# Own rows added by an accumulating gather in rounds 1 and 2 of a graph network

## The edit

In rounds 1 and 2 the own rows are loaded into the ring place that the gather writes, and the gather is issued with an addition as its compute operation, once the load has landed. VectorE's addition (`round_add`) is gone, and the transposes wait for the gather. The load waits until the transposes of the group that held the place four groups earlier are done. In round 1 the load of group 2u+1 is moved from the next unit's start to the end of unit u's list, so that both loads of a unit stand in it; in round 2 the loads keep their places. In the order of VectorE's work in round 2 only the additions are left out.

```diff
@@ -836,11 +836,11 @@
             at = c.g * TILES + j
             return bass.IndirectOffsetOnAxis(ap=edge_i[:, k, at:at + 1], axis=0)
 
-        def gathers(pool, c, to, from_, limit, k, done):
+        def gathers(pool, c, to, from_, limit, k, done, into=ALU.bypass):
             for j in range(TILES):
                 pool.indirect_dma_start(
                     out=to[:, c.s, j, :], out_offset=None, in_=from_, in_offset=index_of(k, c, j),
-                    bounds_check=limit.register, oob_is_err=False).then_inc(done[c.s], 16)
+                    bounds_check=limit.register, oob_is_err=False, compute_op=into).then_inc(done[c.s], 16)
 
         def scatters(pool, c, to, rows, limit, done):
             for j in range(TILES):
@@ -1274,19 +1274,22 @@
 
         def round_gather(pool, c, k, limit):
 
-            taker = "TB" if k < 3 else "w"
-            if (count := due(F[taker], c.n(4))) is not None:
-                pool.wait_ge(F[taker], count)
             to, done = gathered(k)
+            if k < 3:
+                pool.wait_ge(own_in[c.s], due(own_in[c.s], 16 * (c.r + 1)))
+                gathers(pool, c, to, table[k], limit, TAB, done, ALU.add)
+                return
+            if (count := due(F["w"], c.n(4))) is not None:
+                pool.wait_ge(F["w"], count)
             gathers(pool, c, to, table[k], limit, TAB, done)
 
         def load_own(sp, c, k):
 
-            taker = "w" if k < 3 else "mU"
+            taker = "TB" if k < 3 else "mU"
             if (count := due(F[taker], c.n(4))) is not None:
                 sp.wait_ge(F[taker], count)
             if k < 3:
-                sp.dma_start(own_ring[:, c.s, :, :], edge_rows(table[k], c)).then_inc(own_in[c.s], 16)
+                sp.dma_start(gathered(k)[0][:, c.s, :, :], edge_rows(table[k], c)).then_inc(own_in[c.s], 16)
             else:
                 sp.dma_start(flat(own_ring[:, c.s, :, :]), edge_columns(columns["g" if k == 3 else "h"], c))\
                   .then_inc(own_in[c.s], 16)
@@ -1299,13 +1302,6 @@
         def store_columns(sp, c, done, array, from_ring, sent):
             sp.wait_ge(done, due(done, c.n(0)))
             sp.dma_start(edge_columns(array, c), flat(from_ring[:, c.s, :, :])).then_inc(sent[c.s], 16)
-
-        def round_add(dve, c, k):
-            rows, done = gathered(k)
-            dve.wait_ge(done[c.s], due(done[c.s], FOUR * (c.r + 1)))
-            dve.wait_ge(own_in[c.s], due(own_in[c.s], 16 * (c.r + 1)))
-            to = flat(rows[:, c.s, :, :])
-            dve.tensor_tensor(to, to, flat(own_ring[:, c.s, :, :]), ALU.add).then_inc(F["w"], 1)
 
         def round_weigh(dve, c, factor):
             dve.wait_ge(xs_in[c.s], due(xs_in[c.s], FOUR * (c.r + 1)))
@@ -1315,7 +1311,10 @@
                               ALU.mult).then_inc(F["w"], 1)
 
         def round_TB(pe, c, k):
-            pe.wait_ge(F["w"], due(F["w"], c.n(0)))
+            if k < 3:
+                pe.wait_ge(gathered(k)[1][c.s], due(gathered(k)[1][c.s], FOUR * (c.r + 1)))
+            else:
+                pe.wait_ge(F["w"], due(F["w"], c.n(0)))
             if (count := due(F["scan"], c.n(1))) is not None:
                 pe.wait_ge(F["scan"], count)
             transposes(pe, B0, gathered(k)[0][:, c.s, :, :] if k < 3 else e_w[c.s % 2], F["TB"])
@@ -1875,8 +1874,6 @@
                     node_load(sp, c)
                 for c in e.at(1, 0):
                     load_roots(sp, c)
-                for c in e.at(1, 1):
-                    load_own(sp, c, 1)
                 for c in e.at(0, 1):
                     load_segments(sp, c, 0)
                 for c in e.at(2, 1):
@@ -1891,6 +1888,8 @@
                     node_store(sp, c)
                 for c in e.at(0, 0):
                     load_segments(sp, c, 0)
+                for c in e.at(0, 1):
+                    load_own(sp, c, 1)
             run(sp, UNITS[1] // RING, (EDGES[1], NODES[1]), unit)
             all_sent(sp, z_out)
 
@@ -1904,8 +1903,6 @@
                     node_nm(dve, c)
                 for c in n.at(1):
                     node_bn(dve, c)
-                for c in e.at(2, 1):
-                    round_add(dve, c, 1)
                 for c in n.at(4):
                     node_bn2(dve, c)
                 for c in n.at(4):
@@ -1926,8 +1923,6 @@
                     node_ag(dve, c)
                 for c in n.at(6):
                     node_fin(dve, c)
-                for c in e.at(1, 0):
-                    round_add(dve, c, 1)
                 for c in n.at(1):
                     node_rs(dve, c)
                 for c in n.at(4):
@@ -2004,7 +1999,7 @@
             for c in turns():
                 round_gather(pool, c, 1, limit)
 
-        passed(1, 2, EG, "w TB scan mU z1".split(),
+        passed(1, 2, EG, "TB scan mU z1".split(),
                {"xd_in": FOUR, "a_out": ONE, "seg_in": ONE, "root_in": ONE, "z_out": ONE})
 
         def round2_sp(sp):
@@ -2061,17 +2056,13 @@
                 for c in e.at(1, 0):
                     edge_ag2_ready(dve, c)
                 for c in e.at(0, 0):
-                    round_add(dve, c, 2)
+                    round_scan(dve, c, 2)
                 for c in e.at(1, 0):
                     edge_ag2(dve, c)
-                for c in e.at(0, 0):
-                    round_scan(dve, c, 2)
                 for c in e.at(1, 1):
                     round2_xx(dve, c)
                 for c in e.at(1, 0):
                     edge_rec2(dve, c, shift=True)
-                for c in e.at(0, 1):
-                    round_add(dve, c, 2)
                 for c in e.at(1, 1):
                     edge_bn2(dve, c, b_ring[:, c.s, :, :])
             run(dve, UNITS[2] // RING, (EDGES[2], NODES[2]), unit)
@@ -2132,7 +2123,7 @@
             for c in turns():
                 round_gather(pool, c, 2, limit)
 
-        passed(2, 3, EG, "w TB scan mU v xx bn2 ag2 sd2 rec2 shifted nG Tg gT mf feat".split(),
+        passed(2, 3, EG, "TB scan mU v xx bn2 ag2 sd2 rec2 shifted nG Tg gT mf feat".split(),
                {"xs_in": FOUR, "a_out": ONE, "seg_in": ONE, "root_in": ONE, "xd_out": ONE,
                 "b_out": ONE, "c_out": ONE, "d_out": ONE})
```

## What the kernel has to compute

```python
h = jnp.maximum(_layernorm(x, axis=-1), 0.0)
x = x + _L0_gnn_ref(h, edge_index, W1, b1, W2, b2, W3, b3)
h = jnp.maximum(_layernorm(x, axis=-1), 0.0)
x = x + _L1_gnn_ref(h, edge_attr_128, src, dst, edge_weight, ...)

# _L0_gnn_ref: three times, with self loops added to the 25,000 edges
def gcn_conv(x, W, b, src, dst, deg_inv_sqrt):
    h = x @ W
    norm = deg_inv_sqrt[src] * deg_inv_sqrt[dst]
    msgs = h[src] * norm[:, None]
    out = jax.ops.segment_sum(msgs, dst, num_segments=x.shape[0])
    return out + b          # then relu

# _L1_gnn_ref
feat = jax.nn.relu(node_features @ W_pool + b_pool)
msg = feat[src] * w[:, None]
neigh = jax.ops.segment_max(msg, dst, num_segments=N)
...
rst = node_features @ W1_self + neigh @ W1_neigh + b1
h = jax.nn.relu(rst / jnp.maximum(norm of rst, EPS))
msg2 = h[src] * w[:, None]
neigh2 = jax.ops.segment_sum(msg2, dst, num_segments=N) / jnp.maximum(deg, 1.0)[:, None]
out = jax.nn.relu(h @ W2_self + neigh2 @ W2_neigh + b2)
```

## Where the time went without the edit

| what | value |
|---|---|
| median of 3 runs | 2762.1 us (2760.03 to 2768.71) |
| the profiled execution | 2757.4 us, span 2755.5 us |
| TensorE (PE) busy | 2444.2 us, 89% of the span |
| VectorE (DVE) busy | 2171.7 us, 79% |
| ScalarE (ACT) busy | 2001.3 us, 73% |
| GpSimd (POOL) busy | 1788.5 us, 65% |
| the additions of the own rows (L1308) | 98 of 0.688 us (median) |
| chain that ended last | PE 58%, POOL 11%, issue 10%, DVE 8% |

### Profiler output for the unedited kernel

The page is one execution under the profiler, slowest core; times in us unless marked ns, Lnnn a source line. Parts: engine busy times, 40 slices in busy tenths (PEclk is TensorE's granted clock), DMA queues, the critical chain, the costliest instruction groups (busy, mean ns, idle before and its releaser), DMA issues.

```text
span 2755.5 us, 63221 instructions
## 1 busy us (share of the span) xinstructions
PE 2444.2 (89%) x14763; PEld 1776.0 (64%) x14763; DVE 2171.7 (79%) x9010; ACT 2001.3 (73%) x5479; POOL 1788.5 (65%) x1785
## 2 busy tenths in 40 slices
PE   1899999999999999999999877779999999998870
PEld 0566666766666666676777555557777777776550
DVE  2888889998989888897999767658888778885660
ACT  0699998888888888887667567667877766665760
POOL 0377777776666666625777577737666266666777
PEclk9899999999999999999999889889999999998885
DMA  1222236655555555545888699976767578777431
GB/s 42 58 78 77 77 103 162 172 160 160 161 155 160 159 159 161 155 139 166 225 229 229 189 303 306 306 223 205 224 219 217 180 221 240 241 238 221 158 122 63
DMA packets 588238, 486.45 MB, mean 177 GB/s; under 512 B 71388, under 2 KB 485330, under 8 KB 588037
## 3 DMA queue, kind: packets, MB, share of 16 engines
q1 hardware_dynamic: 531588, 395.54, 48.3%
q0 software_dynamic: 56448, 88.86, 12.5%
HBM read 252.93 MB, written 232.77 MB: 176 GB/s over the span
## 4 chain that ended last, share of the span: by engine, by line
PE 58%; POOL 11%; issue 10%; DVE 8%; SPq 5%; ACT 4%; DMA 3%; DVEq 0%; ACTq 0%; POOLq 0%
PE bank L263 12%; POOL node_table L847 7%; PE bank L412 5%; PE bank L526 4%; PE bank L398 4%; PE bank L481 4%; PE bank L893 4%; PE bank L1412 4%; PE bank L279 4%; PE bank L388 4%; PE bank L499 3%; PE bank L1413 3%; DMA root_ring<-root_rows 2%; PE bank L956 2%; POOL out L847 2%
## 5 line engine op out<-in xcount | busy, mean ns | idle before, releaser
L841 POOL DMA_INDIRECT ring<-table,edge_i x784 | 793.9, 1013 | 492.3 <-issue 274.1
L263 PE MATMUL bank<-ident,buf 128*128 128x128 f32 x3136 | 452.9, 284 | 69.9 <-DVE n_nm L506 38.7
L841 POOL DMA_INDIRECT ring<-x,edge_i x392 | 399.4, 1019 | 177.2 <-issue 109.7
L263 PEld LDWEIGHTS bank<-ident,buf 128*128 128x128 f32 x3136 | 376.1, 146 | 179.8 <-issue 162.5
L370 ACT ACTIVATE buf<-ring,n_shift,n_rs 128x128 f32<-128x128 f32 x784 | 321.4, 486 | 7.2 <-DVE n_shift L362 7.2
L463 ACT ACTIVATE buf<-ring,n_shift,n_rs 128x128 f32<-128x128 f32 x784 | 322.1, 492 | 0.9 <-DVE n_shift L455 0.9
L847 POOL DMA_INDIRECT node_table<-edge_t,edge_i x196 | 196.1, 1001 | 160.2 <-DVE edge_t L775 100.8
L884 DVE TENSOR_TENSOR_SCAN buf<-seg_ring,buf,bank 128x512 f32<-128x512 bf16 x192 | 244.1, 1271 | 50.4 <-PE bank L263 39.7
L398 PE MATMUL bank<-buf,w_gcn 128*128 128x512 f32 x392 | 214.9, 632 | 42.8 <-DMA bias<-bias_part 41.0
L499 PEld LDWEIGHTS bank<-ones_col,buf 128*128 128x128 f32 x1568 | 202.8, 195 | 71.7 <-issue 64.0
L841 POOL DMA_INDIRECT e_pg<-node_table,edge_i x196 | 198.1, 1011 | 59.7 <-issue 59.7
(11 more groups left out here) (181 smaller groups left out, 5539.7 us busy)
## 6 DMA issues: line engine op xcount, KB each, us to landing
table<-ring SPq DMA_DIRECT2D x392, 256.0 KB, 3.1
ring<-x SPq DMA_DIRECT2D x196, 256.0 KB
out<-ring SPq DMA_DIRECT2D x196, 256.0 KB
seg_ring<-segment_rows SPq DMA_DIRECT2D x245, 128.0 KB
ring<-table SPq DMA_DIRECT2D x98, 256.0 KB
x_dst<-ring SPq DMA_DIRECT2D x49, 256.0 KB, 2.8
ring<-table,edge_i POOLq DMA_INDIRECT x784
ring<-x_dst SPq DMA_DIRECT2D x49, 256.0 KB, 5.6
```

The source lines that it names most:

```text
L263: last = pe.transpose(to[:, j * P:(j + 1) * P], rows[:, j, :], ident[:, :])
L841: pool.indirect_dma_start(out=to[:, c.s, j, :], out_offset=None, in_=from_, in_offset=index_of(k, c, j), bounds_check=limit.register, oob_ ...
```

## Timing with the edit

Change in run time: +8.9%.

The change makes the kernel slower: 3010.5 us median of four runs (2995.42 to 3016.65) against 2761.1 us, also of four, a ratio of 1.0895 (95% interval 1.0852 to 1.0937), or 249 us more. The profiled execution took 2995.4 us, its span is 2993.6 us.

A forecast was written before the change was run, and what follows sets the result against it. TensorE was taken to bound round 1 and DMA transfers round 2. To 2762 us it added 35 for the order in round 1, 5 for round 2's start and 15 for adding transfers: about 2817 us, range 2772 to 2870.

The forecast's parts named there:

- the price of an adding gather: Rounds 1 and 2: gathers counted at 1.4 us each; adding charged only to DMA transfers in round 2, some 15 us.
- four gathers at the window's pace of 1.4 us: Round 1, after the own load lands: a group's four gathers take 5.6 us, part of 18.3 to 20.8 us.
- TensorE alone to set the time in round 1: Round 1: TensorE sets the time, busy for all 251 us of the stretch, VectorE for 239.
- The 15 us: Round 2: gathers carry about a sixth of the bytes; adding makes their transfers half longer, so 275 us grow by 15.
- The order of load and gather: Round 1: gathers start only once own rows land; 1.6 to 2.9 us more per unit, 40 to 70 us, 35 taken.
- the 3.1 to 5.6 us of the sum: Round 1: time for a group's own rows to land, added to 6.5 us from transposes to load.
- the discount: Round 1: 35 us taken instead of 40 to 70 us, as landings may be shorter there.
- the start of round 2: Round 2: own load is issued well ahead, so the order should cost only some 5 us at its start.
- Transfers set the pace of round 2: Round 2: DMA engines busy 98%, nothing computes for more than 211 of 275 us, so transfers set the pace.
- VectorE's 98 additions are worth nothing: Rounds 1 and 2: removing 98 additions of about 0.7 us gains nothing, as VectorE sets the end in neither.
- The strongest way to the other side: Gathers land soon enough to hide the order, adding costs no DMA time: 2752 us; faster was given 6%.
- the 10 us that round 2 was to gain: Round 2, in the faster case: about 10 us gained where TensorE waited for VectorE's additions.

## Afterwards

### Why the prediction was wrong

The prediction was 2817 us (2772 to 2870), 56 us more; the kernel took 249 us more. The direction was right, for a reason that turned out to be the smaller one.

**Main cause.** A gather that adds holds GpSimd for 1.56 us, one that copies for 1.00 us; with 0.30 us between them the gathers start 1.86 us apart instead of 1.30. Eight of them in a unit (two groups of edges) are 14.9 us. Before, a unit took 10.4 us in round 1 and 11.3 us in round 2 (270.3 us from the first scan to the last, 24 units), so GpSimd sets the pace of both rounds now. With adding gathers alone, all waits and VectorE's additions as before, the kernel took 2951.3 us, 189 us more. With copying gathers and a memset behind each, so that they started the same 1.86 us apart, it took 2943.6 us, 179 us more. That is the same but for 10 us, so it is GpSimd's time at the issue that costs. Some 10 us of the 189 are left for the DMA engines and for how the data land. The Trainium skill says in "Perfetto Trace Analysis", section "DMA Instruction — SWDGE (GPSIMD)", that such an instruction's profiled end is the end of writing descriptors (the orders for the DMA engines) and not of moving data. The trace agrees: in the change the last gather of a group ended at 1389.18 us, and the transposes that waited for its rows to land began at 1391.98 us. The extra time is in GpSimd's own rows, and packets in its queue rose from 56,448 to 100,352 with equal bytes. That the longer issue is the writing for these packets is argued from this; no run separates it.

**The step that failed: the price of an adding gather.** The prediction took "four gathers at the window's pace of 1.4 us" from the copying gathers, and put the cost of adding at the DMA engines in round 2, 15 us. The issue itself was not priced. The prediction took TensorE alone to set the time in round 1, busy for all 251 us of the stretch. But GpSimd already needed 8 x 1.30 = 10.4 us of round 1's unit of 10.4 us: in that stretch it was busy for 178 us, sat between two gathers for 53.9 us, and waited for TensorE for 0.9 us. There was no room for any longer issue. The busy share, 71% of that stretch and 65% of the kernel, hid it, as the 0.30 us before each gather are not counted as busy. The 1.4 us are also too much for a copying gather: 251 us over 179 instructions take in a stretch at the end in which GpSimd had no gather left, and the timeline has them 1.30 us apart. The 15 us were a guess at how much longer the transfers get, and by their own figures (a sixth of 275 us, half longer) they should have been 23 us. Measured, adding cost round 2 94 us, and all but 6 of them are there too when copying gathers are issued at the same pace.

**The order of load and gather.** The prediction said that a group's gathers would start only after its own rows had landed, that this loop is longer than two units in round 1, and worked out 40 to 70 us, then took 35 us "as landings may be shorter". With the new order alone and copying gathers, round 1 took 56 us more from its first to its last scan (250.1 to 306.3), and the loads of own rows landed after 4.2 us (median), inside the 3.1 to 5.6 us of the sum. So the sum was right and the discount wrong. For the start of round 2 it booked 5 us, and the step from round 1's last scan to round 2's first took 6 us more (21.3 to 27.2); from there on round 2 cost 0.3 us (308.4 to 308.7). In the whole kernel that run took 89 us more; by its profile some 28 us of it lie behind round 2, of which 22 us are the pauses of VectorE told below and the rest is open. The two causes overlap: 89 and 189 us make 278, and together they are 249 us. A slow GpSimd hides part of the wait for own rows; in round 1 of the change it waited 17.1 us for them, with copying gathers 65.5 us.

**Transfers set the pace of round 2.** This was right for the kernel before (98% busy, 288 GB/s), but not for the change: 86% and 208 GB/s. The extra load that the adding gathers bring to the DMA engines is real, 0.73 against 0.56 in round 1 at equal speed, and was paid out of idle time there; in round 2, 0.87 against 0.74, it can have cost up to 6 us.

**VectorE's 98 additions are worth nothing.** VectorE got 57 us less work and no stretch became shorter. With the new order and copying gathers round 2 took 308.7 us without its additions and 308.4 us with them before. So this fits, though no run took the additions away and left the order as it was. Taking them away even cost time. In each of three loop turns of round 3, which the diff does not touch, VectorE then pauses for 4.6 and 2.5 us with nothing it waits for. That is the 20 us in the stretch from round 3's first scan to the end (893.0 to 912.7 us), which no step of the prediction held. With a one-column memset in the place of each addition, and so as many VectorE instructions as before, the pauses were gone and the stretch took 893.7 us. The Trainium skill, in "Runtime: NRT & Kernel Launch", section "Instruction fetch mechanics", says that a taken branch to code outside the window that an engine holds stops it for a fetch. The trace fits with that: the instruction queue has 166 packets in the change, with the pauses, 153 in the kernel before and 152 with the memsets in place, both without them. The runs show that removing the instructions from VectorE brings the pauses: adding gathers with the additions kept had none, copying gathers with the additions gone had 21.9 us of them. That they are fetches is argued.

**The strongest way to the other side**, gathers that land soon enough and adding that costs nothing at the DMA engines, fell on the same missing price. Even the order alone, with copying gathers, was 89 us slower, and the 10 us that round 2 was to gain did not show (308.7 against 308.4 us).

### What to carry to other kernels

Before work is moved into a DMA that GpSimd issues, price the issue and not only the bytes: measure one such instruction and multiply by their number in a unit of the stretch where it acts. An engine that is busy for 65% of the whole kernel can be full in that stretch: add the time between its instructions to its busy time, and look at whether it ever waits for anything. A transfer that adds to what another transfer brings makes two parallel steps serial; follow the loop from the place that comes free to the place that is needed, and trust the sum. Where an untouched stretch changes, look for an engine's idle time with no releaser, at a fixed line in each loop turn: it can come from instructions that were taken out of the engine's program elsewhere, and placeholders in their places tell.

### What the runs showed of the hardware

- A gather of 128 rows of 512 bytes held GpSimd for 1.00 us when it copied (median 0.997) and 1.56 us when it added (median 1.558), with 0.30 us to the next in both.
- The same gather was moved in 112 packets more when it added. Over 392 gathers the packets of 512 bytes up to 2 KB rose by 50,176, 128 for each, and those of 2 to 8 KB fell by 6,272, 16 for each: rows that travelled eight to a packet travelled one by one.
- A memset on GpSimd behind a gather filled part of its gap: 0.16 us of issue were left before the next gather instead of 0.30, so 0.70 us of memset moved the pace by 0.56 us.
- Ninety-eight instructions fewer on VectorE (8,912 against 9,010), all in rounds 1 and 2, brought pauses of 4.6 and 2.5 us in each loop turn of a later round, and 13 or 14 packets more in the instruction queue (166 against 153 before and 152 with placeholders).
